# Attention block: queries and keys projected by 512 tokens, chunks 2 and 3 split earlier, bias product and query parts moved

**Profile.** One profiled execution on the slowest core, in us unless ns is written; L12 is line 12 of the kernel. 1 busy time (PEld: TensorE's weight loads), 2 busy tenths in 40 slices (PEclk: granted clock), 3 DMA queues, 4 the chain that ended last, 5 costly groups with the idle time before them and its releaser, 6 DMA issues.

```text
span 285.9 us, 3750 instructions; the slowest of 8 cores (284.4 to 285.9 us)
## 1 busy us (share of the span) xinstructions
PE 278.5 (97%) x1317; PEld 232.9 (81%) x1317; DVE 230.5 (81%) x395; ACT 143.0 (50%) x263; POOL 16.1 (6%) x20
## 2 busy tenths in 40 slices
PE   7899899999999999999999999999999999999995
PEld 6688688888878888888888888888888888888885
DVE  2577667887779998989997899799888989899532
ACT  3585375685357555433655543465555434566100
POOL 1009403000000000000010000001000000000000
PEclk9999999999999999999999999999999999999999
DMA  7979422950000000000465000035700003000012
GB/s 146 284 245 249 143 73 83 189 100 0 2 0 0 2 0 1 0 2 0 166 183 96 0 0 0 0 149 161 134 2 0 1 0 143 7 0 2 0 73 73
DMA packets 7268, 19.37 MB, mean 68 GB/s; under 512 B 849, under 2 KB 1873, under 8 KB 6354
## 3 DMA queue, kind: packets, MB, share of 16 engines
q1 hardware_dynamic: 5138, 14.95, 16.7%
q0 software_dynamic: 2112, 4.19, 8.6%
HBM read 10.75 MB, written 4.19 MB: 52 GB/s over the span
## 4 chain that ended last, share of the span: by engine, by line
PE 93%; DVE 3%; DMA 2%; ACT 1%; SPq 1%; issue 0%
PE o_ps L801 20%; PE o_ps L807 20%; PE o_ps L802 20%; PE o_ps L721 5%; PE o_ps L722 5%; PE o_ps L723 5%; PE s_ps L775 5%; PE s_ps L774 5%; DMA ring<-in_wo_dram 2%; DVE xt_lo L512 1%; PE max_ps L721 1%; PE s_ps L807 1%; PE s_ps L802 1%; PE sum_ps L723 1%; PE max_ps L723 1%; PE max_ps L722 1%
## 5 line engine op out<-in xcount | busy, mean ns | idle before, releaser
L801 PE MATMUL o_ps<-v_hi,prob_hi 128*128 128x512 f32 (+1 forms) x144 | 56.0, 389 | 0.0
L802 PE MATMUL o_ps<-v_lo,prob_hi 128*128 128x512 f32 (+1 forms) x144 | 55.4, 386 | 0.0
L441 ACT ACTIVATE prob_hi<-prob 128x512 fp32r<-128x512 f32 x36 | 22.8, 633 | 48.2 <-PE o_ps L807 44.0
L544 DVE TENSOR_TENSOR key_max<-ring,key_max 128x512 f32<-128x512 f32 x56 | 38.5, 688 | 2.2
L807 PE MATMUL o_ps<-v_hi,prob_lo 128*128 128x512 f32 (+1 forms) x144 | 39.1, 386 | 0.0
L433 ACT COPY ring<-s_ps 128x512 f32<-128x512 f32 x64 | 35.0, 580 | 5.3 <-PE s_ps L775 4.5
L802 PEld LDWEIGHTS o_ps<-v_lo,prob_hi 128*128 128x128 f32 x144 | 27.1, 188 | 5.4
L801 PEld LDWEIGHTS o_ps<-v_hi,prob_hi 128*128 128x128 f32 x144 | 27.0, 188 | 5.4
L807 PEld LDWEIGHTS o_ps<-v_hi,prob_lo 128*128 128x128 f32 x144 | 26.8, 188 | 5.4
L585 DVE TENSOR_TENSOR prob_lo<-prob,prob_hi 128x512 fp32r<-128x512 f32 x36 | 24.7, 686 | 6.6 <-ACT prob L442 6.6
L801 PE MATMUL o_ps<-v_hi,xt_hi 128*128 128x512 f32 x72 | 28.0, 389 | 0.0
(11 more groups left out here) (228 smaller groups left out, 508.7 us busy)
## 6 DMA issues: line engine op xcount, KB each, us to landing
xnat<-in_x_dram SPq DMA_DIRECT2D x4, 1024.0 KB, 7.0
xnat<-bias_row POOLq DMA_DIRECT2D x4, 1024.0 KB, 8.4
out_dram<-xnat SPq DMA_DIRECT2D x3, 1024.0 KB, 3.9
ring<-in_xT_dram SPq DMA_DIRECT2D x5, 512.0 KB, 6.6
ring<-in_wo_dram SPq DMA_DIRECT2D x4, 256.0 KB, 6.6
xt_in<-in_xT_dram SPq DMA_DIRECT2D x2, 512.0 KB, 3.6
ring<-in_wvT_dram SPq DMA_DIRECT2D x3, 256.0 KB, 6.6
out_dram<-xnat SPq DMA_DIRECT2D x3, 256.0 KB, 2.7
```

Of the source, the lines that this page charges most:

```text
L441: nc.scalar.activation(hi_of(n)[:, :], prob[i][:, :], ACT.Exp).then_inc(s_prob_hi, 1)
L544: nc.vector.tensor_tensor(key_max[:, :], place(u, t), before, ALU.max).then_inc(s_key_max, 1)
L801: nc.tensor.matmul(ps[:, cols], hi, v_hi[:, m, cols], start=m == 0, stop=False)
L802: nc.tensor.matmul(ps[:, cols], hi, v_lo[:, m, cols], start=False, stop=False)
```

**Timings so far.**

- median of 3 runs: 287.14 us (286.95 to 307.31)
- the profiled execution: 287.71 us
- its span on the slowest core (core 1): 285.9 us
- spans of the eight cores: 284.4 to 285.9 us
- TensorE busy: 278.5 us, 97%
- VectorE busy: 230.5 us, 81%
- ScalarE busy: 143.0 us, 50%
- GpSimd busy: 16.1 us, 6%
- granted TensorE clock: 1.000 on core 1

**Reference program.**

```python
q = (x @ wq + bq).reshape(b, n, 64)        # n = 2048 tokens, x has 512 channels
k = (x @ wk + bk).reshape(b, n, 64)
v = (x @ wv + bv).reshape(b, n, 512)
energy = jnp.einsum('bnr,bmr->bnm', q, k)
attn = jax.nn.softmax(energy, axis=-1)
out = jnp.einsum('bnm,bmd->bnd', attn, v).reshape(b, c, h, w)
return out @ wo + bo + x
```

**Patch.**

- Keys and queries are projected by 512 tokens (p = 0 to 3), with 512-column matmuls and 64x512 evictions. Projection 0 is done in two halves: chunk 0 ahead of tile 0, chunk 1 ahead of tile 1, both into one bank; its evictions stand ahead of tile 1. Projections 1, 2 and 3 stand ahead of tiles 4, 7 and 11.
- The splits of chunks 2 and 3 stand behind V tiles 0 and 1 (before: 1 and 3), those of 4 and 5 behind 4 and 5 (before: 5 and 7), 6 and 7 behind 7 and 9 (before: 8 and 9). Even projections keep the parts in V's rows 12 to 15, odd ones in `xt_hi` and `xt_lo`, now one tile of 512 tokens each.
- GpSimd's bias product waits for eight `x_low` (chunks 0 to 3) in place of four. ScalarE's copies of scores 1, 3, 5 and 7 wait for the one GpSimd operation that reads their place, in place of score 1 waiting for all. The bias parts are split at tile 4 (before: 3), and the bias matmuls stand behind tile 6 (before: 5), in `sum_ps`.
- The low query parts of the last projection move from tile 13 to step 5 of unit 0.
- The constants `ones_r` and `own_f` are made on VectorE ahead of the weights, and `neg_spread` lies in `wkq_hi`.
- Scores 10 to 15 move by up to one tile.

```diff
-    KQ_AT = {1: 1, 3: 2, 5: 3, 7: 4, 9: 5, 10: 6, 11: 7}
-    SPLIT_AT = {1: 2, 3: 3, 5: 4, 7: 5, 8: 6, 9: 7}
-    SCORES_P1 = [(), (), (0,), (1,), (2, 3), (4,), (5, 6), (7,), (8,), (9, 10), (11, 12), (13, 14), (15,), (), (), ()]
-    LATE_QUERY = 13
-    BIAS_AT = 3
-    BIAS_V = 5
+    KQ_AT = {1: 0, 4: 1, 7: 2, 11: 3}
+    SPLIT_AT = {0: 2, 1: 3, 4: 4, 5: 5, 7: 6, 9: 7}
+    LATE_QUERY = 5
+    SCORES_P1 = [(), (), (0,), (1,), (2, 3), (4,), (5, 6), (7,), (8,), (9,), (10, 11), (12, 13), (14, 15), (), (), ()]
+    BIAS_AT = 4
+    BIAS_V = 6
...
-        neg_spread = xt_hi[1][:, 0:KH, :].rearrange("p k (f i) -> p (k f) i", i=BK)
+        neg_spread = wkq_hi[:, :, :].rearrange("p k (f i) -> p (k f) i", i=BK)
...
+        def xt_parts(p):
+            if p % 2 == 0:
+                return v_hi[:, NT - KT:NT, :], v_lo[:, NT - KT:NT, :]
+            return xt_hi[:, :, :], xt_lo[:, :, :]
+
+        def chunk_parts(c):
+            cols = slice(c % 2 * XC, (c % 2 + 1) * XC)
+            return [part[:, :, cols] for part in xt_parts(c // 2)]
...
-            pool.wait_ge(s_xt_lo, 4)
+            pool.wait_ge(s_xt_lo, 8)
...
-                    if c >= 2 and c != NX - 2:
-                        before = c - 2 if c < NX - 2 else NX - 4
-                        act.wait_ge(s_v_ps, TPX * (before + 1))
+                    if c >= 4:
+                        act.wait_ge(s_v_ps, TPU * (c // 2 - 1))
...
+            def kq_high(p):
+
+                s = unit_cols(p)
+                act.wait_ge(s_kq_ps, p + 2)
                 for dst, src in ((k_hl[0:R, s], 0), (q_hh[R:P, s], R), (q_hh[0:R, s], R)):
-                    nc.scalar.activation(dst, kq_ps[c % 2][src:src + R, 0:XC], ACT.Identity,
+                    nc.scalar.activation(dst, kq_ps[p % 2][src:src + R, :], ACT.Identity,
...
-                if u == FIRST and t == 1:
-                    act.wait_ge(s_bias_part, 2 * KT)
+                if u == FIRST and t % 2 == 1 and t < 2 * KT:
+
+                    act.wait_ge(s_bias_part, max(1, t - 1))
...
-            kq_low(0)
-            dve.wait_ge(s_ident, 4)
-            nc.vector.tensor_scalar(ones_r[:, :], ident[:, 0:1], 0.0, 1.0, ALU.mult, ALU.add).then_inc(s_own, 1)
...
-                if t == LATE_QUERY:
-                    kq_low(NX - 1, keys=False)
...
-                    nc.vector.tensor_copy(bias_row[:, :], max_ps[:, :]).then_inc(s_bias, 1)
+                    nc.vector.tensor_copy(bias_row[:, :], sum_ps[:, :]).then_inc(s_bias, 1)
...
+                    if u == FIRST and m == LATE_QUERY:
+                        kq_low(LAST, keys=False)
...
+            def project_kq(p, cols=slice(0, CH)):
+
+                pe.wait_ge(s_xt_lo, 4 * p + 4 if cols.stop == CH else 1)
+                if p >= 2:
+                    pe.wait_ge(s_kq_hi, 3 * (p - 1))
+                    pe.wait_ge(s_kq_lo, 3 * (p - 1))
+                if p == 3:
                     pe.wait_ge(s_bias, 1)
...
+                    mm = product3(kq_ps[p % 2][:, cols], wkq_hi[:, k, :], wkq_lo[:, k, :], hi[:, k, cols], lo[:, k, cols],
                                   k == 0, k == KT - 1)
...
-            project_kq(0)
+            project_kq(0, slice(0, XC))
...
-                    project_kq(KQ_AT[t])
+                    project_kq(KQ_AT[t], slice(XC if t == 1 else 0, CH))
```

More of the change, by code:

```diff
@@ L63, in attention_block @@
     assert 2 * R == P and NU * CH == N and KT * P == D and D == CH and P // BK == TPU and 2 * XC == CH
-    assert (NT, NX, KT) == (16, 8, 4)
+    assert (NT, NX, KT, TPX) == (16, 8, 4, 2)
     x_v = x.rearrange("(c p t) d -> c p t d", c=NU, p=P)
@@ L104, in attention_block @@
         xt_in = sb("xt_in", [P, KT, XC], fp32)
-        xt_hi = [sb(f"xt_hi{i}", [P, KT, XC], fp32r) for i in range(2)]
-        xt_lo = [sb(f"xt_lo{i}", [P, KT, XC], fp32r) for i in range(2)]
+        xt_hi = sb("xt_hi", [P, KT, CH], fp32r)
+        xt_lo = sb("xt_lo", [P, KT, CH], fp32r)
         v_hi = sb("v_hi", [P, NT, D], fp32r)
@@ L137, in attention_block @@
         own_f = sb("own_f", [P, NB], fp32)
-        neg_spread = xt_hi[1][:, 0:KH, :].rearrange("p k (f i) -> p (k f) i", i=BK)
+        neg_spread = wkq_hi[:, :, :].rearrange("p k (f i) -> p (k f) i", i=BK)
         inv_sum = sb("inv_sum", [P, TPU], fp32)
         prob.append(xt_in[:, 2:4, :].rearrange("p k n -> p (k n)"))
-        prob_hi.append(xt_hi[0][:, 0:2, :].rearrange("p k n -> p (k n)"))
-        prob_lo.append(xt_lo[0][:, 0:2, :].rearrange("p k n -> p (k n)"))
+        prob_hi.append(xt_hi[:, 0, :])
+        prob_lo.append(xt_lo[:, 0, :])
         assert len(prob) == DEPTH
@@ L451, in _ @@
             act.wait_ge(s_bkq_in, 16)
-            kq_high(0)
             for t in range(NT):
@@ L487, in _ @@
             nc.vector.memset(read(warm[:, 0:XC]), 1.0).then_inc(s_warm, 1)
+            dve.wait_ge(s_ident, 4)
+            nc.vector.tensor_scalar(ones_r[:, :], ident[:, 0:1], 0.0, 1.0, ALU.mult, ALU.add).then_inc(s_own, 1)
+            for r in (0, BK):
+                nc.vector.tensor_copy(own_f[r:r + BK, :], ident[r:r + BK, r:r + NB]).then_inc(s_own, 1)
             dve.wait_ge(s_wv_head, 16)
@@ L510, in x_low, with kq_low @@
                 ks = slice(h * KH, (h + 1) * KH)
-                hi, lo = xt_parts(c)
+                hi, lo = chunk_parts(c)
                 nc.vector.tensor_tensor(lo[:, ks, :], xt_src(c)[:, ks, :], read(hi[:, ks, :]), ALU.subtract).then_inc(s_xt_lo, 1)
-            def kq_low(c, keys=True, queries=True):
-                s = slice(c * XC, (c + 1) * XC)
+            def kq_low(p, keys=True, queries=True):
+                s = unit_cols(p)
                 parts = [(k_hl[R:P, s], k_hl[0:R, s], 0, 1)] if keys else []
@@ L520, in kq_low @@
                 for dst, hi, r, n in parts:
-                    dve.wait_ge(s_kq_hi, 3 * c + n)
-                    nc.vector.scalar_tensor_tensor(out=dst, in0=kq_ps[c % 2][r:r + R, 0:XC], scalar=bkq[r:r + R, :],
+                    dve.wait_ge(s_kq_hi, 3 * p + n)
+                    nc.vector.scalar_tensor_tensor(out=dst, in0=kq_ps[p % 2][r:r + R, :], scalar=bkq[r:r + R, :],
                                                    in1=read(hi), op0=ALU.add,
@@ L646, in _ @@
                 x_low(1, h)
-            kq_low(0)
-            dve.wait_ge(s_ident, 4)
-            nc.vector.tensor_scalar(ones_r[:, :], ident[:, 0:1], 0.0, 1.0, ALU.mult, ALU.add).then_inc(s_own, 1)
-            for r in (0, BK):
-                nc.vector.tensor_copy(own_f[r:r + BK, :], ident[r:r + BK, r:r + NB]).then_inc(s_own, 1)
             for t in range(NT):
                 if t in KQ_AT:
-                    kq_low(KQ_AT[t], queries=KQ_AT[t] < NX - 1)
+                    kq_low(KQ_AT[t], queries=KQ_AT[t] < LAST)
                 if 0 < t <= LATE:
@@ L723, in product3, with kq_ready @@
                 return nc.tensor.matmul(ps, stat_lo, mov_hi, start=False, stop=last)
[L725 to L731, removed]
+            def project_kq(p, cols=slice(0, CH)):
[4 more added lines that the diff above has]
+                if p == 3:
                     pe.wait_ge(s_bias, 1)
-                hi, lo = xt_parts(c)
+                hi, lo = xt_parts(p)
                 for k in range(KT):
-                    if c == 0 and k == KH:
+                    if cols.stop < CH and k == KH:
                         pe.wait_ge(s_xt_lo, 2)
-                    mm = product3(kq_ps[c % 2][:, 0:XC], wkq_hi[:, k, :], wkq_lo[:, k, :], hi[:, k, :], lo[:, k, :],
+                    mm = product3(kq_ps[p % 2][:, cols], wkq_hi[:, k, :], wkq_lo[:, k, :], hi[:, k, cols], lo[:, k, cols],
                                   k == 0, k == KT - 1)
                 mm.then_inc(s_kq_ps, 1)
-            def kq_ready(c):
-                pe.wait_ge(s_kq_hi, 3 * (c + 1))
-                pe.wait_ge(s_kq_lo, 3 * (c + 1))
+            def kq_ready(p):
+                pe.wait_ge(s_kq_hi, 3 * (p + 1))
+                pe.wait_ge(s_kq_lo, 3 * (p + 1))
             def k_ready(t):
-                pe.wait_ge(s_kq_hi, 3 * (t // TPX) + 1)
-                pe.wait_ge(s_kq_lo, 3 * (t // TPX) + 1)
+                pe.wait_ge(s_kq_hi, 3 * (t // TPU) + 1)
+                pe.wait_ge(s_kq_lo, 3 * (t // TPU) + 1)
             def make_v(t, between=None):
@@ L756, in make_v @@
                     pe.wait_ge(s_o_free, KT)
-                s = slice(t % TPX * P, (t % TPX + 1) * P)
-                hi, lo = xt_parts(t // TPX)
+                s = slice(t % TPU * P, (t % TPU + 1) * P)
+                hi, lo = xt_parts(t // TPU)
                 for k in range(KT):
@@ L861, in _ @@
                     if k == 0:
-                        kq_ready(1)
+                        kq_ready(0)
                     k_ready(k)
@@ L865, in _ @@
                 if t == BIAS_V:
-                    kq_ready(2)
+                    kq_ready(1)
                     pe.wait_ge(s_own, 3)
@@ L870, in _ @@
                     ones = ones_r[:, :].to_broadcast([P, P])
```

(4 more changed lines are left out.)

5 lines of the change are left out of this document (1 added, 4 removed).

**Effect.** Faster: a run takes 0.76% less time than it did.

The median of the changed kernel is 285.27 us (14 runs, 284.8 to 286.64), that of the kernel before 287.52 us in the 14 runs beside it: a ratio of 0.9924, 95% interval [0.9914, 0.9934]. So the change takes off 2.2 us (1.9 to 2.5), within 2%. The profiled execution took 286.64 us, with a span of 284.8 us.

The account below looks back on a forecast made before the run. TensorE, busy 97% of the span, was taken to bound the kernel; 0.48 + 0.18 + 1.41 + 0.56 - 0.2 = 2.4 us less than the median 287.14 gave 284.7 us, with 284.0 to 286.5 us for 8 in 10.

Parts of the forecast that it names:

- Term 1: Projection stage on TensorE: 512-column instead of 256-column matmuls save 0.48 us, six V tiles losing a 256-column neighbour 0.18 us.
- Term 2: Projection stage: TensorE's wait for the low part of chunk 2, 1.41 us, goes whole.
- Term 3: End of projection stage: TensorE's wait for the spread row of negated maxima goes, 0 to 0.56 us, taken as 0.56.
- the lower bound of its range: Chunk 2's wait: 0.7 us gained if, at upper eviction prices, the first score waits 0.7 for queries of projection 0.
- The new wait: At projection 2, TensorE waits for chunk 5's subtraction on VectorE: 0 to 0.7 us, up to 1.9, taken as 0.2.
- The sum: Whole kernel: 0.48 + 0.18 + 1.41 + 0.56 - 0.2 = 2.4 us less, forecast median 284.7 us.
- A: Rival: the wait moves to projection 2 and gives back 0.8 to 1.9 us, 285.3 to 286.4 us; chance 0.24.
- B: Rival: the waits stay, chunk 3 being late at projection 1 behind wider evictions; 286.7 us; chance 0.08.
- C: Rival: GpSimd's bias product is late at bias_hi, making the kernel slower than before, 289.2 us; chance 0.08.
- costed at nothing: Unit 0: the two moved query parts, 1.5 us on VectorE, are taken up by its 1.6 us of idle time.

**Why the prediction came out as it did.**

**Term 1 (0.48 + 0.18) held.** Undone in part it gives back 0.51 us, where 36 of the pairs at 13 ns and three V tiles at 0.03 make 0.57. By the 2.5 ns that the Trainium skill ("TensorE: Matmul & The Clock Gate", section "Back-to-back issue gap") has for one isolated matmul it would have been 0.1, an estimate; these traces show some 13 ns, and the measurement decides. The other three V tiles, 0.09 us, were not undone.

**Term 2 (1.41) had the right cause and the wrong size.** The wait is gone, and the earlier split is what took it away: it does so alone in the kernel before, and in the changed kernel even with GpSimd early. But 1.41 was read on the profiled core, the one core of eight with a wait of 1.2. Take Terms 1 and 3 (0.66 and 0.56) from each core's gain in the stage: 1.3 us is left for Term 2 on that core, and 0.5 to 0.7 on the other seven. That is the lower bound of its range or below it, for another reason than the one given there. A term sized from one core is the step that failed. Nor is 0.7 the wait's size in every execution: with the query parts moved alone, which leaves this wait in, it is 0.3 to 1.2 us on the four cores at clock 1.00 in the stage.

**Term 3 (0.56) held.** The spread row follows without a gap; undoing it makes the wait return on all cores, doing it alone removes it. The block maximum keeps 0.42 us of its margin, ahead of the gather.

**The new wait (-0.2) did not come.** Core 4's projection stage began 19.06 - 18.09 = 0.97 us later than the one the forecast was made on. Shifted by that, projection 1 was forecast at 33.77 and projection 2 at 47.37; they start at 33.77 and 47.38. Chunk 5 was to be ready at 46.97 and is at 46.91, so the spare time is 0.47 for 0.4. The estimates for what no row showed were good: 0.68 for 0.65 (ScalarE's 64x512) and 0.74 for 0.75 (VectorE's). The 0.2 was kept for key maximum 1, which met only the end of GpSimd's last operation and took 0.78, not 1.3 to 1.8.

**The sum.** 2.4 was forecast and 2.2 measured; the median is 285.3 where 284.7 was named, of which 0.4 is the reference itself (287.52 in the 14 runs, 287.14 in the three). That the sum came so near is in part luck. The kernel's time is that of its slowest core, and in the two profiled executions the weight stage starts a core's projections up to 1.7 us later or earlier than before, so the slowest core isn't always the one with the longest wait. With 0.7 for Term 2 and no new wait the sum is 1.9, the lower end of the measured gain (1.9 to 2.5). Why 2.2 came out and not 1.9 is not shown, since one execution of the kernel before has a trace and the wait differs from core to core and from run to run.

**The rivals.** A fell with the 0.47 us of spare time. For operations with two SBUF operands the traces agree with the lock that the Trainium skill describes ("SBUF — State Buffer", section "SBUF: two separate sides"): pairs of 1.28 us take 2.15 to 2.96 beside GpSimd's operations. Here no such pair stood there any more. B fell because chunk 3 had 3.15 us to spare (2.3 forecast); with the old split places it is what happens, at 2.6 us. C fell with 1.4 us to spare at bias_hi. Forced, it has the chain that was described, but its price, a us for each us late, was too low: the second wait and the clock come on top.

The late query parts were costed at nothing, and are: in unit 0 VectorE's idle time between 103 and 118 us shrinks from 1.6 to 0.2 us, and TensorE waits nowhere there.

**What to carry to other kernels.**

Before you price a wait from the profiled core, read it on all cores: here the slowest core had the longest wait, 1.2 us where the others had 0.3 to 0.5, and the time of a kernel follows whichever core is slowest after the change. Where one engine stretches another's work, moving the stretched work earlier may be enough, and moving the disturber alone may push the stall to the next consumer. Here a spare time of 0.4 us was forecast to 0.1 us, with durations from rows of the same or the nearest shape and the order of each queue written out.

**What was not expected of the hardware.**

A standstill of TensorE can cost more than its length. After 2.09 us between starts (with a wait of 0.4 to 1.1 us shortly before) cores 1, 4, 5 and 6 ran at about half of full speed for some 3 to 3.5 us, 0.427 us for a 512-column matmul instead of 0.227, which is the 1.2 GHz level instead of 2.4, and cores 0, 2, 3 and 7 did not. After 2.96 us cores 0, 2 and 6 did as well, core 6 with a granted clock of 0.50 from 38 to 42 us, and the other five did not. The kernel before stood still for 1.2 us and went on at full speed. The Trainium skill ("TensorE: Matmul & The Clock Gate", section "Part 1: The HAM clock gate (the "warmup" mystery)") ties the clock to how busy TensorE has been, and the seven stalls behind which it fell agree with that. Why it held behind the other nine, of the same lengths, stayed open.

The same change is worth 0.76% where TensorE had its full clock, 0.7% in the medians at 0.96 to 0.98 on the mean of a core, and 0.3% (0.1 to 0.5) on a chip whose cores had 0.945 to 0.96. That the clock is the reason was not shown.
